# Order of work around the join of two stages: table load, expert block, bias product, first similarity

**Trace summary.** How to read it: one execution, slowest core, us unless ns; L and a number is a source line. 1 busy time by engine, 2 the same in 40 slices (tenths; PEclk the granted TensorE clock), 3 DMA queues, 4 the chain that set the end, 5 groups by cost and what they waited for, 6 DMA issues and landing times.

```text
span 131.8 us, 3325 instructions; the slowest of 8 cores (129.2 to 131.8 us)
## 1 busy us (share of the span) xinstructions
PE 107.1 (81%) x1102; PEld 89.0 (68%) x1102; DVE 114.1 (87%) x650; ACT 77.4 (59%) x177; POOL 68.0 (52%) x117
## 2 busy tenths in 40 slices
PE   5999997979999999999989999170005996999970
PEld 5988885868989989777977443150005995839960
DVE  1778899999998979994697999999999999999830
ACT  4049725396887859576165346729990105999510
POOL 4325786989989997786091797632007331100000
PEclk9999999999999999999999999955555599999999
DMA  3469999970000000000000000000000000000011
GB/s 111 177 233 304 288 344 332 336 264 12 7 2 0 0 0 7 0 0 0 0 5 0 2 0 0 2 0 0 2 0 7 0 5 5 0 0 5 0 40 45
DMA packets 3473, 8.36 MB, mean 63 GB/s; under 512 B 512, under 2 KB 1024, under 8 KB 3072
## 3 DMA queue, kind: packets, MB, share of 16 engines
q1 hardware_dynamic: 3312, 8.11, 18.5%
q10 hardware_dynamic: 144, 0.03, 0.1%
HBM read 7.88 MB, written 0.26 MB: 62 GB/s over the span
## 4 chain that ended last, share of the span: by engine, by line
DVE 23%; PE 19%; ACT 13%; POOL 5%; issue 2%; ACTq 0%; POOLq 0%
PE pair_bank L563 6%; DVE bidx L1201 4%; DVE X L1294 3%; PE out_bank L593 3%; ACT xn L657 3%; DVE posu L1242 3%; PE mid_bank L563 3%; POOL rs L845 2%; DVE eprod L1261 2%; DVE best L1194 2%; DVE bidx L1217 2%; ACT distance L785 2%; PE low_bank L385 2%; DVE top L1236 1%; ACT X L790 1%
## 5 line engine op out<-in xcount | busy, mean ns | idle before, releaser
L563 PE MATMUL pair_bank<-Yw,X 128*128 128x48 f16 (+2 forms) x256 | 8.6, 198 | 12.2 <-DVE X L1294 12.0
L563 PEld LDWEIGHTS pair_bank<-Yw,X 128*128 128x128 f16 x256 | 8.4, 106 | 12.8 <-DVE X L1294 12.8
L322 PE MATMUL pair_bank<-wc,xT_sb 128*128 128x256 f32 x64 | 16.4, 381 | 0.0
L845 POOL TENSOR_TENSOR rs<-ve,half_pow 128x4 f32<-128x4 f32 (+2 forms) x12 | 14.5, 1210 | 3.4 <-ACT ve L636 1.9
L647 ACT ACTIVATE scaled<-pair_bank,rs 128x256 f32<-128x256 f32 x31 | 12.6, 473 | 6.0 <-PE pair_bank L322 5.2
L1013 DVE BATCH_NORM_STATS2 st<-x_sb 128x6 f32<-128x128 f32 x60 | 13.5, 279 | 0.2
L370 PE MATMUL out_bank<-out_w_sb,gcos 128*128 128x128 f32 x60 | 12.2, 285 | 1.7 <-POOL gcos L896 1.7
L657 ACT ACTIVATE xn<-x_sb,sh,rs 128x128 f32<-128x128 f32 x29 | 11.9, 486 | 2.3 <-POOL sh L849 2.3
L896 POOL TENSOR_TENSOR gcos<-state,table 128x256 f32<-128x256 f32 x16 | 11.4, 731 | 2.3 <-DVE state L1096 1.7
L322 PEld LDWEIGHTS pair_bank<-wc,xT_sb 128*128 128x128 f32 x64 | 11.0, 190 | 1.0 <-ACT wc L678 0.2
L371 PE MATMUL out_bank<-out_w_sb,gsin 128*128 128x128 f32 x60 | 11.6, 275 | 0.0
(11 more groups left out here) (230 smaller groups left out, 290.9 us busy)
## 6 DMA issues: line engine op xcount, KB each, us to landing
x_sb<-x SPq DMA_DIRECT2D x8, 256.0 KB, 7.3
xT_sb<-xT SPq DMA_DIRECT2D x8, 256.0 KB, 7.4
key_sb<-key_w SPq DMA_DIRECT2D x1, 1296.0 KB, 12.5
wq_sb<-query_w SPq DMA_DIRECT2D x1, 1024.0 KB, 15.2
expert_sb<-expert_w SPq DMA_DIRECT2D x1, 1024.0 KB, 16.9
out_dram<-bias SPq DMA_DIRECT2D x2, 128.0 KB, 2.5
out_w_sb<-out_w SPq DMA_DIRECT2D x1, 128.0 KB, 6.0
w_in<-in_w SPq DMA_DIRECT2D x1, 96.0 KB, 3.0
```

What stands on the lines that cost most here:

```text
L322: m = pe.matmul(spec_p[c], xT_sb[:, g, c * P:(c + 1) * P], wc[:, :], start=True, stop=True)
L563: ins = pe.matmul(o[:, 0:w], hot(m, b * TB + t), Yt[:, first:first + w], start=(h == 0), stop=(h == 1))
L845: ins = pool.tensor_tensor(rs[:, k, c], ve[:, k, c], half_pow[:, c], ALU.pow)
```

**Timings so far.**

| what | before |
|---|---|
| time, median of 3 | 133.01 us |
| time of the profiled execution | 133.69 us |
| span of its slowest core (core 2) | 131.8 us |
| spans of its eight cores | 129.2 to 131.8 us |
| busy: PE / DVE / ACT / POOL | 107.1 / 114.1 / 77.4 / 68.0 us |
| granted clock of TensorE, 50 to 80 us, every core | 1.00 |
| granted clock, 88 to 100 us, every core | 0.50 |
| granted clock, 104 to 108 us, cores 0 to 7 | 0.91 1.00 0.78 0.94 1.00 0.95 0.74 0.92 |
| chain that ended last, by engine | DVE 23%, PE 19%, ACT 13%, POOL 5% |

**Computes.**

```python
def kernel(x):                       # x: (8, 512, 128)
    # stage 1, all 8 sequences on every core (the statistics below need them all)
    x = x + attn(_layernorm(x))      # decays, a rotating scan over 512 steps, projection
    # stage 2
    z = _layernorm(x)
    q = einsum('bnd,de->bne', z, w_q)                 # 128 -> 2*8*128
    mean, var = q.mean((0, 1)), q.var((0, 1))         # over all tokens
    q = (q - mean) * rsqrt(var + eps) * gamma + beta
    sim = einsum('pbnhd,hkpd->pbnhk', q, keys)        # 32 keys, 2 axes, 8 heads
    sx, ix = top_k(sim[0], 8); sy, iy = top_k(sim[1], 8)
    scores, indices = top 8 of all pairs sx + sy      # an expert out of 1024
    h = gelu_tanh(z . down_embed[indices])
    h = softmax(scores) * h
    return x + sum over experts of h * up_embed[indices]
```

**Patch.** The tensor engine's list loses the third bias product ahead of the wide products and gets it behind the first fold; the first similarity stands ahead of the second fold. One expert block instead of two is computed early, and the banks of the others move with it; the last blocks each wait for their bank. On ScalarE, the warm activation that loads the Gelu table stands ahead of group 5's normalisation (`normalise2(LAST - 2)`), the first Gelu ahead of group 6's statistics, and the copies of the first similarities stand in another order among those of the folds.

```diff
-        hidden_p = [bank[i] for i in (7, 2, 3, 7, 4, 5, 6, 3)]
+        hidden_p = [bank[i] for i in (7, 3, 7, 4, 5, 6, 3, 7)]
...
-        EARLY = 2
+        EARLY = 1
...
                 pe.wait_ge(moments_done, 1)
-                first_bias(2)
...
                 folded(0)
+                first_bias(2)
                 pe.wait_ge(centred, 1)
+                first_similarities(0)
                 folded(1)
-                first_similarities(0)
                 first_similarities(1)
                 folded(2)
                 folded(3)
...
-                for l in range(EARLY + TILES - 1, LO - 1):
+                for l in range(EARLY + TILES - 1, LO):
+                    pe.wait_ge(g_done, l - 4 + (l == 4))
                     hidden(l)
-                pe.wait_ge(g_done, EARLY + 1)
-                hidden(LO - 1)
...
+                act.activation(warm[:, 0:1], eps_row[:, 0:1], ACT.Gelu_apprx_tanh)
                 normalise2(LAST - 2)
-                act.activation(warm[:, 0:1], eps_row[:, 0:1], ACT.Gelu_apprx_tanh)
+                experts(0)
                 with_eps(LAST + 3)
-                experts(0)
                 for g in range(LAST - 1, GROUPS):
                     normalise2(g)
...
                 for k in range(CHUNKS):
                     act.wait_ge(fold_mm, k + 1)
                     act.copy(fold_M[:, k * W:(k + 1) * W], wide_p[k][:, 0:W]).then_inc(fold_done, 1)
-                    if k % 2:
-                        keep_first(k - 1)
+                    if k < 2:
                         keep_first(k)
+                keep_first(2)
+                keep_first(3)
```

**After the run.** Run time went up by 1.0%.

The changed kernel took 134.81 us (median of 6 executions, 134.37 to 135.07) where the kernel before, run beside it, took 133.47 us. The ratio is 1.0102, 95% interval 1.0058 to 1.0146: slower by about 1%.

What follows compares the result with a forecast made beforehand. VectorE was taken to bound the kernel from the first max8 at 70.2 us, with any shift of it passing to the end. Gains of 0.25 + 0.05 + 0.1 = 0.4 us gave 132.6 us, 8 in 10 between 132.0 and 133.3.

Steps and rivals of the forecast that it cites:

- this stretch at the full clock: TensorE's folds and first similarities near 70 us: timed by who releases whom, with no clock fall forecast there.
- the strongest way to a slower time: TensorE's half clock at 104 to 108 us: a later full clock on the slowest core gives 133.5 us.
- 0.5 us of slack: Behind the first max8: of about 0.5 us only 0.1 counts, and the later chunks have that much slack.
- the 0.4 us: Whole forecast gain, 0.25 + 0.05 + 0.1 us, passing from the first max8 to the end.
- The table load: ScalarE, ahead of group 5's normalisation: the 1.28 us load falls into 1.40 us idle; nm and followers 0.2 to 0.25 us earlier.
- the bias product's removal: TensorE, ahead of the wide products: without the third bias product, 0.05 us more gained.
- The expert block moved back: Ahead of the exponentials: adds 0.86 us TensorE, about 0.45 ScalarE; they end near 85.5, sum 86.0, off the path.

**Why the prediction was wrong.**

The prediction was 132.6 us, no difference above 1%; the kernel became slower by about 1%, 134.81 us.

*The main cause.* With the first similarity ahead of the second fold, TensorE stands still 0.36 us in front of the second similarity, waiting for ScalarE's copy of the second fold. On one to three of the eight cores its granted clock then falls to half near 70 us and stays there for up to 7 us. On the profiled one, VectorE waits 1.3 us for similarities and 1.4 us for the exponentials, and the core ends at 132.5 us where the other seven end at 130.0 to 130.9 us. Two unread products in that wait, and nothing else, took the changed kernel to 132.71 us, with no core out of 80 at a mean clock under 0.932. The order of the first similarity and second fold alone, with the copies that go with it, put into the kernel before, made it 134.87 us: 6 of 32 cores had such a long fall, and in the one execution with a trace six of eight cores had a long or a short one. In the trace of the kernel before the clock was at 1.00 on every core from 50 to 80 us, and none of its 288 cores in 36 executions had a mean as low as 0.910.

*That the prediction took this stretch at the full clock* is the step that failed. It counted the moves of work on TensorE by who releases whom, and asked of the clock only when it comes back after 100 us, at 0.5 us. So it named TensorE's clock as the strongest way to a slower time, but at another place and at a third of the price or less: one core with a long fall cost 1.6 to 1.8 us between executions of one kernel. What it could have asked is where TensorE pauses in the stretch that is reordered. From the start of the first fold to the end of the second similarity it paused once before, 0.33 us ahead of the second fold; after the change it pauses 0.1 us ahead of the first similarity and 0.36 us ahead of the second, on an undisturbed core and on the fallen one alike, and with the wait filled only the 0.1 us are left. The Trainium skill, "TensorE: Matmul & The Clock Gate", section "What's actually happening", says that the full clock is granted for recent activity and is not the default; the trace agrees so far as the clock reads 1.00, then 0.50 behind these pauses, and 1.00 again once the engine had worked on without a pause.

*That the second similarity and later chunks had 0.5 us of slack* failed as well. A copy from the second fold is in front of the second similarity, which is in front of the third fold; TensorE takes them in order. The second fold moved 0.43 us back in the span, so the third and fourth did too, and VectorE waited 0.22 us for the third chunk. The first max8 was 0.43 us earlier, the last one ended at the same time (73.38 against 73.37 us). So on a core with the full clock the 0.4 us arrived at the first max8 and was 0 at the last one of the first tokens; the prediction took all of it as passing to the end.

*The table load* went as said: 1.28 us moved into ScalarE's idle time, nm released by VectorE's statistics, 0.25 us earlier, and the first inverse root of the variances 0.24 us earlier (65.54 less 0.09, against 65.69 us). That the bias product's removal would add 0.05 us is not seen: between nm and that inverse root nothing more was won.

*The expert block moved back* was off the path while the clock is full, as said: with one early block instead of two, and nothing else changed, the kernel before took 133.09 us, ratio 0.9993 (0.9964 to 1.0021), and VectorE did not wait for the exponentials. But its term was mis-sized. The exponentials were to end 0.6 us later, near 85.5 us; on an undisturbed core of the changed kernel they end at 86.18 us, 1.3 us later, and of 1.39 us of slack ahead of the sum 0.19 us is left. With a fallen clock nothing is left, and VectorE waits 1.4 us. The changed kernel with two early blocks again took 133.75 us, and its fallen cores had a median span 1.7 us above those at 0.93 instead of 2.4 us. So of the loss, the fall is the larger part and needs no help; the block makes it dearer by about 0.7 us.

*What stays open.* The filler adds work and takes a pause away at once; which of the two keeps the clock no run here separates. Nor is the length of one pause the whole of it, as the 0.33 us ahead of the second fold left the clock at 1.00 before. Why one core falls and its neighbour with the same timeline does not stays open too. The bias product moved alone, and ScalarE's copies reordered alone, were not tried, and short falls can be counted only in the one execution of each kernel that has a trace.

**What to carry to other kernels.**

Before you reorder short TensorE products between waits, look at where the engine will pause between them and at the granted clock of that stretch on every core; a new pause of a third of a microsecond can cost nearly two, and on a metric of the slowest core one core in eight is enough. If a mean over cores shows no change and the maximum does, list the clock of each core of each execution first, and read a trace by stretches, since a mean over the span can hide a short fall. And when an early start is won for one consumer, follow the producers behind it in their own order up to the last chunk, since an engine that works in order hands the delay to the next one.

**What the runs showed of the hardware.**

- The fall of the clock is a matter of chance per core: long falls on 6 of 32, 15 of 80, 19 of 80, 6 of 32 and 5 of 48 cores in the kernels with the new order, on none of 288 and none of 80 with the old one, on none of 80 with the new one filled. The traces hold ten falls. The four long ones came 2.4 to 3.1 us behind the start of the first fold and lasted 6.5 to 6.8 us; the six short ones came 3.2 to 4.1 us behind it and lasted a little over 3 us.
- Unread work made a kernel faster: two 128x128 products of about 0.22 us each took 2.1 us off the changed one.
- The table load took 1.28 us, with 0.02 us between the end of the activation ahead of it (52.92 us) and its start. The Trainium skill, "ScalarE: Activation LUTs", section "What ACT_TABLE_LOAD costs", gives 1283 ns for the load, which agrees, and 1380 ns of draining on top, of which this trace shows nothing; the measurement decides, and 1.28 us is the price here.
